# Cross-attention and a 32-expert layer on one core: the softmax division moved behind the values product, and the experts' row gathers paced and transposed by pairs

## The chip, the core and the metric

One core of a Trainium2 chip runs the whole block as one program. The metric is device time in microseconds; the kernel before takes 10040.92 us (median of three runs, 10036.34 to 10051.27). Matrix products run on TensorE (PE), vector work on VectorE (DVE), activations and copies on ScalarE (ACT), small arithmetic and indirect DMAs on GpSimd (POOL); SyncE (SP) issues the plain DMAs.

## The reference

`x` is 16 x 512 rows of 1024 numbers, `ctx` 16 x 512 rows of 256. First cross-attention with 16 query heads of 64 in 4 groups, keys and values both being `ctx`:

```python
x = x + softmax(q(layernorm(x)) @ k(ctx).T / 8) @ v(ctx) @ Wc.T + bc
```

Then a mixture of experts: each of the 8192 rows goes to 8 of 32 experts, with weights from a softmax over its 8 largest router logits:

```python
h = layernorm(x)
x = x + sum over the 8 chosen e of weight[e] * (silu(h @ gate[e]) * (h @ up[e])) @ down[e]
```

`gate` and `up` are 1024 x 384 per expert, `down` 384 x 1024. Dividing a head's probabilities by their row sum before the product with the values, or its output after it, is the same in exact arithmetic.

## The kernel before

Every float32 operand is split into a rounded high part and a low rest, and a product is made of three (high x high, high x low, low x high) matmuls. There are three stages: attention (64 tiles of 128 rows, time 80 to 3200 us), a small schedule, and the experts (144 tiles of 512 table slots).

**Attention.** A tile walks through 16 heads (steps), each engine in an order written by hand in its `tile` function. At step h PE makes `scores` of head h+3, `transpose_probs` of head h, one part of `values` of the group before, and at steps 1 to 7 `project` of the tile before (L793, 48 matmuls in all, plan in `PROJECT`). ACT copies the high part of the transposed probabilities (`copy_probs_hi`, L432) and takes `exponent` of head h+3 (L419). DVE takes `maximum` of head h+3 (L549), `invert` of head h+2 (L554), `normalise_probs` of head h+1 (L560, but on ACT for the four heads of `ACT_HEADS`, L424), and `copy_probs_lo` (L566). Steps 0, 4, 8 and 12 also end a group: ACT copies one half of the output bank (`copy_out_low`, L439), DVE adds both halves (`sum_out`, L576), and one step later ACT and DVE split the sum (`split_out_hi` L445, `split_out_lo` L580) for `project`. After `project`, DVE adds the residual (L591, steps 7 and 8) and takes statistics (L524, L528, steps 8 and 9), POOL works out the second layer norm's factors in 12 chained small operations (`factors`, L303 to L324), ACT normalises (`normalise2`, L451, step 12), PE transposes (steps 13 and 14), and PE runs the router (L822, step 15). Router results are turned into table rows two tiles later, and POOL writes the table by eight indirect DMAs per tile (`scatter`, L346). SP loads a tile's `x` (L277) and stores two results (L266, L268).

**Experts.** A tile belongs to one expert and has 512 slots; a tile with 64 or 128 and more free slots runs its products over 448 or 384 columns (`products`, L1520). The schedule puts an expert's smaller tiles first. POOL gathers the tile's rows by 16 indirect DMAs ("runs", L1285) of 128 quarter rows of 1 KB, and adds the results to the output by four indirect DMAs (L1297). The gathers of tile t are paced by PE's progress in tile t-2, the first at 11 of 21 marks of its gate and up products, and are mixed with the four scatters of tile t-2. DVE transposes the rows in eight operations (`transpose_rows`, L1398), each over all 16 runs, so the first waits for the last gather; they stand between `hidden(t-1, 0)` and `hidden(t-1, 1)` in DVE's order. `hidden` (L1421 to L1426) makes the input of the `down` products (L1513), and the last third of those waits for `hidden(t-1, 2)`. ACT and DVE split the weights into high and low parts anew for every tile (L1334, L1340, L1409, L1414). SP loads weights only where the expert changes (31 times).

Of the kernel before, what the change touches and what calls it, by code (L numbers as in the profile page):

```python
# [56 lines left out]
def moe_block(nc, x, ctx_in, Wc, bc, gate_w, gate_proj, up_proj, down_proj, out):  # L57
# [16 lines left out]
    QUARTERS = SLOT_ROWS // P  # L74
    MOST_TILES = (T * TOP_K + E * (SLOT_ROWS - 1)) // SLOT_ROWS
# [9 lines left out]

    xn_dram = nc.dram_tensor("xn_rows", (T + SLOT_ROWS, D), F32, kind="Internal").ap()
# [5 lines left out]
    with top:  # L92
# [13 lines left out]
        with attention_mem:  # L106
# [29 lines left out]
            o_sum = sb(attention_mem, "o_sum", [P, 2, P], F32)  # L136
            x2 = sb(attention_mem, "x2", [P, D], F32)
# [4 lines left out]
            row_inv = sb(attention_mem, "row_inv", [P, H], F32)  # L142
# [6 lines left out]
            VAR, ROOT, ERR, FIX, SCALE, SHIFT = range(6)  # L149
            NEWTON_STEPS = 3  # L150
            FACTOR_STEPS = 2 + 3 * NEWTON_STEPS
# [32 lines left out]
            scores_done, max_ready, exp_ready, probs_ready = sem("scores_done"), sem("max_ready"), sem("exp_ready"), sem("probs_ready")  # L184
            probs_ready_act = sem("probs_ready_act")
# [12 lines left out]
            fence = {n: sem(f"fence_{n}") for n in ("dve", "pool")}  # L198
# [12 lines left out]
            ACT_HEADS = (1, 4, 9, 13)  # L211
# [8 lines left out]
            SCATTER_HEADS = (11, 12, 13, 14, 15)  # L220
# [41 lines left out]
            def _(sp):  # L262
# [12 lines left out]
                def load_x(t):  # L275
                    wait(sp, x2_ready, 2 * (t.i - SC) + 2)
                    sp.dma_start(x_t[t.s][:, :], x_rows[bass.ds(t.i * P, P), :]).then_inc(x_in[t.s], 16)  # L277

                def tile(t):
                    load_x(t)  # L280
                    if t.back2:
                        store(t.i - 2)
                    if t.s == 2 and not (isinstance(t.b, int) and t.b == B - 1):
                        load_ctx(t.b + 1)

                load_ctx(0)
# [8 lines left out]
            def _(pool):  # L295
# [7 lines left out]
                def factors(f, mv, scale, chain, before, signal):  # L303
# [13 lines left out]
                    step(pool.tensor_scalar(column(ROOT).bitcast(I32), column(VAR).bitcast(I32), -0.5, ROOT_SEED, ALU.mult, ALU.add))  # L317
                    for n in range(NEWTON_STEPS):
                        last = n == NEWTON_STEPS - 1
                        step(pool.tensor_scalar(column(ERR), column(ROOT), column(ROOT), column(VAR), ALU.mult, ALU.mult))  # L320
# [789 lines left out]
def experts_stage(nc, sb, sem, banks, sched_row, tiles_over, xn_dram, table, gate_proj, up_proj, down_v, out, *,  # L1110
# [21 lines left out]
    with mem:  # L1132
# [190 lines left out]
        def _(act):  # L1323
# [50 lines left out]
            for c in range(DC):  # L1374
                x_hi(0, c)
# [203 lines left out]
```

## Time and profile before

| what | value |
|---|---|
| median of three runs | 10040.92 us |
| lowest, highest | 10036.34, 10051.27 us |
| the profiled execution's own time | 10032.66 us |
| its span, first to last instruction | 10030.9 us |
| mean granted TensorE clock | 0.968 |
| busy share of the span: PE, DVE, ACT, POOL | 92%, 67%, 46%, 53% |

The span leaves out the little that lies before the first and after the last instruction. Busy shares are means over two long stages that are limited in different ways, so they are read by stage, in the rows below.

### The profile page before, as it was taken

To read this page: it belongs to the slowest core of one execution; us is meant where nothing else is said; L and a number is where in the kernel's file an instruction comes from. 1 tells how busy PE (TensorE), PEld (TensorE's weight loads), DVE (VectorE), ACT (ScalarE), POOL (GpSimd) and SP (SyncE) were. 2 spreads that over 40 slices of the span, in tenths; PEclk is the share of its full clock that TensorE was granted. 3 is DMA by queue.
4 is the path that set the end of the run, shared out by engine and by line. 5 is a ranking of instruction groups with operands and counts; after the bars stand their busy time and mean duration, and the time that the engine had idled before them with its cause. 6 is when DMAs were issued, how large, how long until landed. Compare 5 with 4: busy or idle time off the path is not lost.

```text
span 10030.9 us, 164567 instructions
## 1 busy us (share of the span) xinstructions
PE 9222.8 (92%) x44592; PEld 7704.0 (77%) x44593; DVE 6705.8 (67%) x11579; ACT 4634.6 (46%) x7714; POOL 5363.2 (53%) x5081
## 2 busy tenths in 40 slices
PE   7888888888885899999999999999999999999998
PEld 5666666666664788888888888788888888888887
DVE  7888888888885556666655656566665656565555
ACT  6676677677774333333333334333333333333333
POOL 2444344444443566666655656656665656655564
PEclk8999999999997999999999999999999999999999
DMA  1111111111111455555555555556555555555554
GB/s 75 35 37 37 36 41 35 35 35 39 38 37 47 98 109 109 110 115 128 113 104 107 115 122 109 110 109 130 112 114 106 106 111 108 127 110 106 109 119 80
DMA packets 582616, 884.11 MB, mean 88 GB/s; under 512 B 321810, under 2 KB 395538, under 8 KB 582035
## 3 DMA queue, kind: packets, MB, share of 16 engines
q0 software_dynamic: 209920, 604.72, 28.9%
q1 hardware_dynamic: 372242, 274.31, 11.0%
q8 instruction: 167, 2.74, 0.1%
q14 instruction: 287, 2.34, 0.1%
HBM read 1031.23 MB, written 375.92 MB: 140 GB/s over the span
## 4 chain that ended last, share of the span: by engine, by line
PE 51%; issue 5%; DVE 4%; POOL 4%; DMA 2%; ACT 1%; POOLq 0%; DVEq 0%; SPq 0%
PE bank L1490 32%; PE bank L1513 19%; POOL xg L1285 3%; DMA xg<-xn_rows,gather_row 2%; DVE xT L1398 2%; POOL out_rows L1297 2%; DVE h_lo L1426 1%; DVE h L1421 1%; DVE h_hi L1424 1%; DVE gu_lo L1409 0%; ACT gated L1345 0%; DVE xT_lo L1403 0%; ACT rows_out L1352 0%; DVE rows_out L1433 0%; DVE gather_row L1391 0%
## 5 line engine op out<-in xcount | busy, mean ns | idle before, releaser
L1285 POOL DMA_INDIRECT xg<-xn_rows,gather_row x2304 | 2767.2, 1201 | 2326.7 <-issue 1233.3
L1490 PE MATMUL bank<-xT_hi,gu_hi 128*128 128x512 f32 (+2 forms) x6912 | 2552.6, 369 | 118.5 <-DVE xT_lo L1403 75.0
L1490 PE MATMUL bank<-xT_lo,gu_hi 128*128 128x512 f32 (+2 forms) x6912 | 2545.4, 368 | 0.0
L1490 PE MATMUL bank<-xT_hi,gu_lo 128*128 128x512 f32 (+2 forms) x6912 | 2545.4, 368 | 0.0
L1345 ACT ACTIVATE gated<-bank 128x512 f32<-128x512 f32 x432 | 258.6, 599 | 3171.9 <-PE bank L1490 3171.9
L1297 POOL DMA_INDIRECT out_rows<-rows_out,entry_now x576 | 1321.8, 2295 | 390.4 <-issue 229.1
L1490 PEld LDWEIGHTS bank<-xT_hi,gu_hi 128*128 128x128 f32 x6912 | 1299.9, 188 | 290.0 <-issue 121.4
L1513 PE MATMUL bank<-d_hi,h_hi 128*128 128x512 f32 x3162 | 1263.3, 400 | 181.7 <-DVE h_lo L1426 181.3
L1490 PEld LDWEIGHTS bank<-xT_lo,gu_hi 128*128 128x128 f32 x6912 | 1300.6, 188 | 160.7
L1490 PEld LDWEIGHTS bank<-xT_hi,gu_lo 128*128 128x128 f32 x6912 | 1300.2, 188 | 160.0
L1398 DVE STREAM_TRANSPOSE xT<-xg 128x512 f32<-128x512 f32 x1152 | 717.0, 679 | 941.4 <-DMA xg<-xn_rows,gather_row 941.4
L1513 PE MATMUL bank<-d_lo,h_hi 128*128 128x512 f32 x3162 | 1249.5, 395 | 0.0
L1513 PE MATMUL bank<-d_hi,h_lo 128*128 128x512 f32 x3162 | 1248.6, 395 | 0.0
L419 ACT ACTIVATE probs<-bank,neg_max 128x512 f32<-128x512 f32 x1024 | 704.3, 688 | 638.0 <-DVE neg_max L549 636.9
L1409 DVE TENSOR_TENSOR gu_lo<-gu_raw,gu_hi 128x2048 fp32r<-128x2048 f32 x432 | 976.4, 2287 | 30.9 <-ACT gu_hi L1334 21.9
L1433 DVE TENSOR_SCALAR rows_out<-bank,entry_now 128x512 f32<-128x512 f32 x576 | 431.1, 749 | 823.6 <-PE bank L1513 823.6
L1352 ACT ACTIVATE rows_out<-bank,entry_now 128x512 f32<-128x512 f32 x576 | 397.2, 690 | 1137.8 <-PE bank L1513 1095.0
L1421 DVE TENSOR_TENSOR h<-bank,gated 128x512 f32<-128x512 f32 x432 | 293.6, 680 | 886.5 <-ACT gated L1345 882.2
L1513 PEld LDWEIGHTS bank<-d_hi,h_hi 128*128 128x128 f32 x3162 | 604.8, 191 | 358.3 <-issue 236.6
L1334 ACT ACTIVATE gu_hi<-gu_raw 128x2048 fp32r<-128x2048 f32 x432 | 809.4, 1907 | 70.1 <-DMA gu_raw<-in_L_ffn_up_proj 62.3
L766 PEld LDWEIGHTS bank<-ident,probs 128*128 128x128 f32 x4096 | 510.3, 148 | 416.7 <-DVE probs L560 314.6
L766 PE MATMUL bank<-ident,probs 128*128 128x128 f32 x4096 | 672.9, 290 | 165.5 <-DVE probs L560 162.6
(157 smaller groups left out, 15386.0 us busy)
## 6 DMA issues: line engine op xcount, KB each, us to landing
gu_raw<-in_L_ffn_gate_proj SPq DMA_DIRECT2D x576, 384.0 KB
gu_raw<-in_L_ffn_up_proj SPq DMA_DIRECT2D x576, 384.0 KB
d_raw<-in_L_ffn_down_proj SPq DMA_DIRECT2D x144, 1536.0 KB
xg<-xn_rows,gather_row POOLq DMA_INDIRECT x2304
x_t<-in_x SPq DMA_DIRECT2D x64, 512.0 KB, 4.0
out_rows<-x SPq DMA_DIRECT2D x64, 512.0 KB, 2.7
xn_rows<-xn SPq DMA_DIRECT2D x64, 512.0 KB
entry_in<-slot_table SPq DMA_DIRECT2D x580, 4.0 KB
```

Of the source, the lines that this page charges most:

```text
L419: act.activation(probs[h % 4][:, :], S_BANK[h % 2][:, :], ACT.Exp, bias=neg_max[:, h:h + 1], accum_out=row_sum[:, h:h + 1]).then_inc(exp_r ...
L766: last = nc.tensor.transpose(PT_BANK[h % 2][:, c * P:(c + 1) * P], probs[h % 4][:, c * P:(c + 1) * P], ident[:, :])
L1285: pool.indirect_dma_start(out=xg[:, m, :], out_offset=None, in_=quarter_rows, in_offset=bass.IndirectOffsetOnAxis(ap=gather_row[:, m:m + 1 ...
L1297: pool.indirect_dma_start(out=out, out_offset=bass.IndirectOffsetOnAxis(ap=entry_now[:, q, 0:1], axis=0), in_=rows_out[:, q, :], in_offset ...
L1334: act.activation(gu_hi[:, :, :, cols], gu_raw[:, :, :, cols].rearrange("p n c m -> p c n m"), ACT.Copy).then_inc(guhi_ready, 1)
L1352: act.activation(rows_out[:, q, 0:512], D_BANK[q][0][:, :], ACT.Copy, scale=entry_now[:, q, 1:2].bitcast(F32)).then_inc(left_ready, 1)
L1398: dve.transpose(xT[:, c, :].rearrange("p (m r) -> p m r", r=QUAD), xg[:, :, c * QUAD:(c + 1) * QUAD]).then_inc(xt_ready, 1)
L1409: dve.tensor_tensor(gu_lo[:, :, :, cols], gu_raw[:, :, :, cols].rearrange("p n c m -> p c n m"), gu_hi[:, :, :, cols].bitcast(F32), ALU.su ...
L1421: dve.tensor_tensor(h[:, :], GU_BANK[2 * j + 1][:, :], gated[j % 2][:, :], ALU.mult).then_inc(h_ready, 1)
L1433: dve.tensor_scalar(rows_out[:, q, 512:1024], D_BANK[q][1][:, :], entry_now[:, q, 1:2].bitcast(F32), None, ALU.mult).then_inc(right_ready, 1)
L1490: last = nc.tensor.matmul(bank[:, 0:cols], w[:, c, n, j * P:(j + 1) * P], v[:, c, 0:cols], start=(c == 0 and w is gu_hi and v is xT_hi), s ...
L1513: last = nc.tensor.matmul(D_BANK[q][n][:, 0:cols], v[:, k, q * P:(q + 1) * P], w[:, k, n * 512:n * 512 + cols], start=(k == ks[0] == 0 and ...
```

## The change

In attention: `normalise_probs` goes from both engines, PE transposes the bare exponentials, `invert` runs once per group of four heads (at steps 2, 6, 10 and 14) and turns the four columns round with a small DVE transpose; SP stores them to DRAM by four DMAs and loads them back, spread over 64 partitions each, by two; POOL multiplies a group's `o_sum` by them (`normalise_out`) before it is split. The factors' Newton step takes two operations and not three. The eight table scatters are spread, one per head, and the query transposes move from steps 8 to 11 to steps 9 to 12. `x` is loaded two tiles ahead.

In the experts stage: a transpose takes two runs over all eight chunks, so it waits for two gathers only; the transposes are spread over the tile; the gathers are paced from 9 of 45 finer marks on, one each three marks, all ahead of the four scatters; `gate_up_lo` of two thirds moves ahead of `hidden(t-1, 2)`, and ACT's `gate_up_hi` of the same two ahead of `silu(t-1, 2)`. An expert's smaller tiles come last. SP loads gate and up together ahead of `load_rows`, and waits at a tile's end for its `down` weights.

```diff
-                def invert(i, h):
-                    dve.wait_ge(exp_ready, H * i + h + 1)
-                    dve.reciprocal(row_inv[:, h:h + 1], row_sum[:, h:h + 1]).then_inc(inverse_ready, 1)
-                def normalise_probs(i, h):
...
-                    dve.tensor_scalar(probs[h % 4][:, :], probs[h % 4][:, :], row_inv[:, h:h + 1], None, ALU.mult
-                                      ).then_inc(probs_ready, 1)
+                def invert(i, g):
+                    heads = slice(GROUP_HEADS * g, GROUP_HEADS * (g + 1))
+                    dve.wait_ge(exp_ready, H * i + GROUP_HEADS * (g + 1))
+                    dve.reciprocal(row_inv[:, heads], row_sum[:, heads]).then_inc(inverse_ready, 1)
+                    dve.wait_ge(inverse_ready, G * i + g + 1)
+                    wait(dve, inverse_stored, 64 * (G * i + g - 1))
+                    dve.transpose(inv_turned[g % 2][:, :], row_inv[:, :]).then_inc(inverse_turned, 1)
...
                 def transpose_probs(i, h):
+                    pe.wait_ge(exp_ready, H * i + h + 1)
                     wait(pe, ptlo_copied, H * i + h - 1)
...
+                def widen_inverse(i, g):
+                    n = G * i + g
+                    hold(inverse_turned, n + 1)
+                    wait(sp, inverse_wide, 32 * n)
+                    for k in range(P // BLOCK):
+                        heads = slice(BLOCK * k + GROUP_HEADS * g, BLOCK * k + GROUP_HEADS * (g + 1))
+                        sp.dma_start(inv_dram[g % 2, :, BLOCK * k:BLOCK * (k + 1)], inv_turned[g % 2][heads, :]
+                                     ).then_inc(inverse_stored, 16)
+                    hold(inverse_stored, 64 * n + 64)
+                    wait(sp, onorm_ready, n - 1)
+                    for r in range(2):
+                        sp.dma_start(inv_wide[g % 2][HEAD_DIM * r:HEAD_DIM * (r + 1), :, :],
+                                     inv_dram[g % 2].rearrange("(a two) q -> two a q", two=2)[r:r + 1, :, :].to_broadcast([HEAD_DIM, 2, P])
+                                     ).then_inc(inverse_wide, 16)
...
+                def normalise_out(i, g):
+                    n = G * i + g
+                    hold(osum_ready, 2 * n + 2)
+                    hold(inverse_wide, 32 * n + 32)
+                    hold(otlo_ready, n)
+                    pool.tensor_tensor(o_norm[:, :, :], o_sum[:, :, :], inv_wide[g % 2][:, :, :], ALU.mult
+                                       ).then_inc(onorm_ready, 1)
...
+                        step(pool.tensor_scalar(column(ERR), column(at), column(at), column(VAR), ALU.mult, ALU.mult))
+                        step(pool.tensor_scalar(column(to), column(ERR), -3.0 * grown * grown, column(at), ALU.add, ALU.mult))
...
                 def split_out_hi(i, g):
-                    act.wait_ge(osum_ready, 2 * (G * i + g) + 2)
+                    act.wait_ge(onorm_ready, G * i + g + 1)
...
-            NEXT_STATS, NEXT_NORM, NEXT_SPLIT, NEXT_QUERIES = (1, 2), 5, 6, (8, 9, 10, 11)
+            NEXT_STATS, NEXT_NORM, NEXT_SPLIT, NEXT_QUERIES = (1, 2), 5, 6, (9, 10, 11, 12)
+            SCATTERS = {7: (0,), 8: (1,), 9: (2,), 12: (3,), 13: (4,), 14: (5,), 15: (6, 7)}
```

The experts' part (POOL, DVE, ACT, SP and the schedule):

```diff
-        PACES = MC * (DC - 1)
-        GATHERS_AT_PACE = (11, 13, 15, 17, 19, 21)
-        GATHERS_BETWEEN = ((0, 9), (9, 11), (11, 13), (13, 15))
+        ROWS_AFTER = (0, 2, 5)
+        GATE_PACES, DOWN_PACES = MC * (2 * DC - 1), 2 * NH * (Q - 1)
+        PACES = GATE_PACES + DOWN_PACES
+        GATHER_AT = tuple(range(9, GATE_PACES + 1, 3)) + tuple(GATE_PACES + n for n in (2, 4, 5))
...
+            def gather(t):
+                hold(rows_made, t + 1)
+                for m in range(RUNS):
+                    pair, second = divmod(m, 2)
+                    if not second:
+                        hold(xt_ready, PAIRS * (t - 1) + pair + 1)
+                    if not (isinstance(t, int) and t < 2):
+                        hold(pace, PACES * (t - 2) + GATHER_AT[m])
...
             def tile(t):
-                for q in range(Q):
-                    gather(t, range(*GATHERS_BETWEEN[q]))
-                    scatter(t - 2, q)
-                gather(t, range(GATHERS_BETWEEN[Q - 1][1], RUNS))
+                gather(t)
+                scatter(t - 2)
...
+            def transpose_rows(t, pair):
+                dve.wait_ge(gathered[pair], 32 * (t + 1))
+                if pair == 0:
+                    wait(dve, xt_lo, DC * t)
+                dve.transpose(xT[:, :, 2 * pair * QUAD:2 * (pair + 1) * QUAD].rearrange("p c (m r) -> p m c r", r=QUAD),
+                              xg[:, 2 * pair:2 * pair + 2, :].rearrange("p m (c r) -> p m c r", r=QUAD)).then_inc(xt_ready, 1)
...
+            def tile(t):
+                rows_to_gather(t + 1)
+                transpose_rows(t, 0)
+                transpose_rows(t, 1)
+                for k in range(MC):
+                    down_lo(t - 1, k)
+                transpose_rows(t, 2)
+                transpose_rows(t, 3)
+                hidden(t - 1, 0)
+                transpose_rows(t, 4)
+                transpose_rows(t, 5)
+                hidden(t - 1, 1)
+                transpose_rows(t, 6)
+                transpose_rows(t, 7)
+                gate_up_lo(t, 0)
+                gate_up_lo(t, 1)
+                hidden(t - 1, 2)
+                right_rows(t - 1, 0)
+                gate_up_lo(t, 2)
+                for c in range(DC):
+                    x_lo(t, c)
+                    if c in ROWS_AFTER:
+                        right_rows(t - 1, 1 + ROWS_AFTER.index(c))
...
             def tile(t):
+                load_entries(t)
+                load_gate_up(t - 1)
+                load_rows(t - 2)
+                load_down(t - 1)
+                hold(d_loaded, 16 * t)
...
-            do(dve.tensor_tensor(smaller[:, :, :], index[:, :].unsqueeze(1).to_broadcast([P, 2, SCHED_COLS]),
-                                 tile_mark[:, :, :], ALU.is_lt))
+            do(dve.tensor_tensor(past[:, :, :], index[:, :].unsqueeze(1).to_broadcast([P, 2, SCHED_COLS]),
+                                 tile_mark[:, :, :], ALU.subtract))
+            do(dve.tensor_scalar(smaller[:, :, :], past[:, :, :], 0.0, None, ALU.is_ge))
```

## Rows read from the trace of the kernel before

**Rows 1.** Windows by stage: busy us per engine, then PEclk, DMA share, GB/s

```profile
80.00:3200.00 3120.00, 2648.56 (x14112) 2063.24 (x14112) 2587.36 (x6289) 2155.74 (x4627) 1257.28 (x2156) 0.95 0.11 36
3300.00:10031.00 6731.00, 6504.62 (x30168) 5585.44 (x30167) 4037.21 (x5143) 2428.84 (x3007) 4048.71 (x2846) 0.99 0.54 111
```

**Rows 2.** Groups by line of DVE, 80 to 3200 us

```profile
L560 DVE TENSOR_SCALAR probs<-probs,row_inv 128x512 f32<-128x512 f32 x762 | 382.8, 502 | 0.0
...
L554 DVE RECIPROCAL row_inv<-row_sum 128x1 f32<-128x1 f32 x1015 | 154.2, 152 | 0.0
```

**Rows 3.** Who waited for whom, 80 to 3200 us: total, times, longest

```profile
PE bank L766 <- DVE probs L560: 159.7, 247, 3.5
```

**Rows 4.** Timeline of PE through one attention tile: start us, us, [idle before]

```profile
1263.30 0.48 PE L754 MATMUL bank<-kT,qT 128*128 128x512 f32 x1
...
1268.58 0.66 PE L766 MATMUL bank<-ident,probs 128*128 128x128 f32 x4 [0.44 <-DVE probs L560]
...
1272.14 0.66 PE L766 MATMUL bank<-ident,probs 128*128 128x128 f32 x4 [0.58 <-DVE probs L560]
...
1287.12 0.40 PE L754 MATMUL bank<-kT,qT 128*128 128x512 f32 x1
...
1307.05 1.87 PE L822 MATMUL bank<-gate_sb,xn2T 128*128 128x32 f32 x16
```

**Rows 5.** Timeline of DVE, steps 8 and 9 of the same tile

```profile
1290.14 0.87 DVE L576 TENSOR_TENSOR o_sum<-bank,o_low 64x256 f32<-64x256 f32 x2 [0.59 <-ACT o_low L439]
1291.03 0.69 DVE L591 TENSOR_TENSOR x<-bank,x_t 128x512 f32<-128x512 f32 x1
...
1294.07 0.42 DVE L580 TENSOR_TENSOR oT_lo<-o_sum,oT_hi 128x256 fp32r<-128x256 f32 x1
```

**Rows 6.** Timeline of ACT, steps 9 and 12 of the same tile

```profile
1293.63 0.41 ACT L445 ACTIVATE oT_hi<-o_sum 128x256 fp32r<-128x256 f32 x1
...
1301.55 1.24 ACT L451 ACTIVATE xn<-x,ln 128x1024 f32<-128x1024 f32 x1 [0.17 <-POOL ln L324]
```

**Rows 7.** Timeline of POOL, steps 6 to 12 of the same tile

```profile
1285.40 2.44 POOL L334 TENSOR_TENSOR xq<-xn,xq 128x1024 fp32r<-128x1024 f32 x1 [0.87 <-ACT xq L398]
...
1295.76 0.24 POOL L316 TENSOR_SCALAR ln<-mv 128x1 f32<-128x1 f32 x1 [3.19 <-DVE mv L528]
...
1301.25 0.26 POOL L324 TENSOR_SCALAR ln<-mv,ln 128x1 f32<-128x1 f32 x1 [0.20 <-POOL ln L322]
```

**Rows 8.** Timeline of SP: a broadcast load in the setup, the schedule's store and load

```profile
1.95 8.37 SPq L907 DMA_DIRECT2D bias_row<-in_L_xattn_bc  x1
...
3211.50 0.38 SPq L1104 DMA_DIRECT2D tile_schedule<-sched  x1
3213.58 0.30 SPq L1106 DMA_DIRECT2D sched_row<-tile_schedule  x1
```

**Rows 9.** The page's costliest groups: busy, mean ns, idle before and its releaser

```profile
L1513 PE MATMUL bank<-d_hi,h_hi 128*128 128x512 f32 x3162 | 1263.3, 400 | 181.7 <-DVE h_lo L1426 181.3
```

**Rows 10.** Timeline of DVE and PE in two expert tiles, one stalled

```profile
4426.13 0.71 DVE L1398 STREAM_TRANSPOSE xT<-xg 128x512 f32<-128x512 f32 x1 [17.37 <-DMA xg<-xn_rows,gather_row]
...
4433.06 0.77 PE L1513 MATMUL bank<-d_hi,h_hi 128*128 128x512 f32 x1 [11.35 <-DVE h_lo L1426]
...
5079.13 0.47 PE L1513 MATMUL bank<-d_hi,h_hi 128*128 128x512 f32 x1 [0.30 <-DVE h_lo L1426]
```

**Rows 11.** Windows of the experts stage, columns as in the first group

```profile
3400.00:9900.00 6500.00, 6309.58 (x29336) 5424.36 (x29334) 3926.51 (x5004) 2359.16 (x2921) 3950.92 (x2780) 0.99 0.54 113
...
5000.00:5100.00 100.00, 99.70 (x453) 84.64 (x452) 61.47 (x75) 37.83 (x46) 58.62 (x42) 1.00 0.45 89
```

**Rows 12.** DMA queues and issues, 5216 to 5222 us, while an expert's weights load

```profile
q1 hardware_dynamic: 902, 1.31, 105.5%
...
xg<-xn_rows,gather_row POOLq DMA_INDIRECT x4
```

**Rows 13.** Timeline of POOL as an expert's weights load: a gather held up

```profile
4398.47 9.27 POOL L1285 DMA_INDIRECT xg<-xn_rows,gather_row  x1 [0.31 <-issue]
```

More of the change, by code:

```diff
@@ L136, in moe_block @@
             o_sum = sb(attention_mem, "o_sum", [P, 2, P], F32)
+            o_norm = sb(attention_mem, "o_norm", [P, 2, P], F32)
+            inv_wide = [sb(attention_mem, f"inv_wide{n}", [P, 2, P], F32) for n in range(2)]
             x2 = sb(attention_mem, "x2", [P, D], F32)
@@ L284, in tile @@
                         load_ctx(t.b + 1)
+                    for g in range(G):
+                        widen_inverse(t.i, g)
+                for n in range(2):
+                    load_x(n, n)
                 load_ctx(0)
@@ new lines, in scatter @@
+                def scatter(j, ks):
+                    if ks[0] == 0:
+                        hold(entry_ready, j + 1)
+                    for k in ks:
+                        pool.indirect_dma_start(
+                            out=table, out_offset=bass.IndirectOffsetOnAxis(ap=slot_i[:, k:k + 1], axis=0),
+                            in_=entry[:, k, :], in_offset=None, bounds_check=TABLE_ROWS - 1, oob_is_err=True,
+                        ).then_inc(table_written, 16)
+                def tile(t):
+                    for h in range(H):
+                        if h in OUT_SUM and (t.back1 or not OUT_SUM[h][0]):
+                            normalise_out(t.i - OUT_SUM[h][0], OUT_SUM[h][1])
+                        if h == 2 and t.next:
+                            factors1(t.i + 1)
+                        if h == 6 and t.next:
+                            queries_lo(t.i + 1, t.next_s)
+                        if h in SCATTERS and t.back2:
+                            hold(pthi_copied, H * t.i + h + 1)
+                            scatter(t.i - 2, SCATTERS[h])
+                        if h == 10 and t.back1:
+                            factors2(t.i - 1)
@@ L375, in _ @@
                 factors1(0)
[L376 to L377 removed]
+                queries_lo(0, 0)
                 all_tiles(pool, tile)
+                for g in (G - 2, G - 1):
+                    normalise_out(TILES - 1, g)
+                scatter(TILES - 2, range(TOP_K))
                 factors2(TILES - 1)
[L380 to L382 removed]
+                scatter(TILES - 1, range(TOP_K))
@@ L1375, in _ @@
                 x_hi(0, c)
+            for j in range(1, MC):
+                gate_up_hi(0, j)
             tile(1)
             tiles_from(act, 2, used, tile)
-            start_of(used - 1)
+            for k in range(MC):
+                down_hi(used - 1, k)
+            for j in range(MC):
+                silu(used - 1, j)
             for q in range(Q):
@@ L1387, in rows_to_gather @@
                 dve.wait_ge(entry_loaded, 16 * KQ * (t + 1))
-                wait(dve, gathered, 16 * RUNS * t)
+                for pair in range(PAIRS):
+                    wait(dve, gathered[pair], 32 * t)
                 if isinstance(t, int) and t == 0:
@@ L1516, in down @@
                                                 stop=(k == MC - 1 and v is h_lo))
+                    if k < MC - 1 and q < Q - 1:
+                        last.then_inc(pace, 1)
                 if ks[-1] == MC - 1:
```

306 lines of the change are left out of this document (117 added, 189 removed).

## The prediction

> **What bounds the kernel now.** First the windows by stage [rows 1]: attention takes 3120 us for 64 tiles, 48.8 us each, with PE, DVE and ACT busy 85, 83 and 69%, so no engine is full and the stage is bound by how the engines wait for each other. The experts take 6731 us for 144 tiles, and there PE is busy 6504.6 us, 97%: that stage is PE's, and only what makes PE wait can be won.
>
> In attention the timeline of PE shows what a tile's length is made of [rows 4]. From the router's end (1263.30) to the end of `project` (1287.12) PE runs 23.8 us almost without a break: this stretch is PE's own work plus two waits for normalised probabilities, 0.44 and 0.58 us. From 1287.12 to the next router (1307.05) PE mostly waits, 19.9 us, for a chain over the other engines. With the router's 1.9 us that makes 45.6 us, a tile that carries no keys (the others are longer). The chain's links: DVE waits at step 8 for ACT's `copy_out_low`, adds, and only then takes the residual [rows 5]; at step 9 `split_out_lo` starts at 1294.07, just behind ACT's `split_out_hi` (1293.63 and 0.41), and the last statistics follow it [rows 5, 6]; POOL's 12 chained operations take from 1295.76 to 1301.51, 5.75 us [rows 7]; ACT starts `normalise2` at 1301.55, having waited 0.17 us for them [rows 6]; transposes, copies and the router end it. The change takes its largest piece of work, 762 scalings of 502 ns [rows 2], from DVE, but few of them lie on this loop.
>
> In the experts the page's row of the down products holds nearly all of PE's idle time: 181.7 us, 181.3 of it for `h_lo` [rows 9]. The timelines show why [rows 10]: in a stalled tile DVE sits 17.37 us before the first transpose, for the last gather; `hidden` stands behind the transposes, and PE waits 11.35 us. An undisturbed tile keeps 0.30 us of that wait. After a stall the granted clock falls as well: the whole stage reads 0.99, a window without a stall 1.00 [rows 11].
>
> **The change, part by part.**
>
> Division in attention. Off DVE go 762 scalings (383 us) and three of four reciprocals (1015 of 152 ns, about 115 us) [rows 2]; off ACT the 254 others. PE then waits for `exponent`, two steps ahead, and no longer for a scaling one step ahead. On the loop this is worth: the two waits in PE's stretch, 1.02 us per tile [rows 4], 64 x 1.02 = 65 us. All such waits together are 159.7 us [rows 3], 2.5 per tile; the rest lies in steps 8 to 15, beside the chain. Tiles that carry keys make DVE later in steps 2 and 6 and so make more of the wait: I add 1 us in every fourth tile, 16 us. In the chain, DVE's step 9 gets no shorter, because `split_out_lo` waits for ACT all the same; what is removed there turns into idle time.
>
> Shorter factors. Three operations of 12 go, about 0.48 us each (5.75/12 [rows 7]), and one unchained one comes: 1.2 us sooner. But ACT was only 0.17 us from being late itself [rows 6], and the fourth query copy, moved to step 12, now stands in front of `normalise2`, where one of ACT's scalings leaves. I take 0.25 us per tile, 16 us; the ends are 0 and 1.2 us (77).
>
> POOL's product. A 128 x 1024 operation takes 2.44 us [rows 7], so 128 x 256 is estimated at 0.61 us, four per tile. The tightest is step 8's: `o_sum` ends at 1291.0 [rows 5]. POOL has then done `queries_lo` and the bias (two of 2.44 us from 1285.40 [rows 7]) and a scatter, so it is free near 1291.6, the product ends near 1292.4, and ACT wants it at 1293.63 [rows 6]. So 1.2 us of cover: cost nothing. With the cover gone ACT's split, DVE's split and the statistics behind it move by the excess, at most 0.61 us four times a tile (156 us in all).
>
> Turning the reciprocals. On DVE 256 small transposes, not shown before: between 0 and the 0.71 us of a 128 x 512 one [rows 10], nearer to the small reciprocal's 0.15; I take 0.2 us, with the self wait 0.45 at steps 2, 6, 10 and 14. At 2 and 6 PE's stretch hides it, at 10 and 14 ACT's copies do: nothing, at the worst 2 x 0.45 x 64 = 58 us. On SP, 24 DMAs more per tile. A store and the issue that depends on it are 2.1 us apart [rows 8]. Four issues of 0.38, that landing, two issues and a second landing make some 6.5 us per group, four times 26 of 45 us. The result is needed six steps, some 17 us, after it starts. The stores of `x2` and `xn2` and the loads of `x` stand behind it on SP; they move by under a tile's half, `x` comes two tiles ahead, and the residual that needs the stored `x2` out of the way comes at step 7. Nothing. Scatters one per head: the same eight issues, nothing. Attention: -65 - 16 - 16 = **-97 us**, ends 0 and -230.
>
> Experts. Gathers begin after 27 matmuls of tile t-2, not half way (0.22 us each, 453 in 100 us [rows 11]: 6 us), one each nine matmuls (2 us), and end about 39 us into it; transposes start 10 us later, in the next tile. POOL is busy 28 us per tile [rows 11], so the pace holds even in a 384-column tile (144 matmuls at three quarters of 0.22 us and 54 at 0.22, some 36 us). The 17 us wait before the transposes goes [rows 10], and `hidden` is late no more. Of 181.7 us [rows 9] the undisturbed 0.25 us in 140 tiles stays, 35: -147 us. The clock's hundredth is 63 us of 6310 [rows 11], 32 to 95 by rounding; I take -45. Moved ahead of `hidden(t-1, 2)` are two `gate_up_lo`: they fill the time in which DVE waited for the third gate product, and in a 384-column tile end about when it does; I leave 0.5 us for it within the 35. Scatters behind all gathers end some 4 us into the next tile, and their buffer is written again some 25 us later. `down` weights are held for a tile ahead: nothing. Smaller tiles last: the same products, but weights now load during a small tile (rivals). The schedule's four more operations: +1 us. Experts: **-191 us**, ends -100 and -240.
>
> The sum stands against the profiled execution's own 10032.66 us: 10032.7 - 97 - 191 = 9745. The median of three is 8 us above that execution: **9753 us**.
>
> **Rivals.**
>
> Weights too late. Gate and up now must land before the third `silu` can run on ACT. They are issued about 7 us before a tile and wanted 16 (384 columns) to 21 us into it, so 23 us at the tightest. At 1.31 MB in 6 us [rows 12], 3 MB take 14 us alone. While they load, only their queue moves (902 packets, 105.5% of the engines), though POOL issued four gathers [rows 12], and a gather is held for 9.27 us [rows 13]: the weights go first, and the gathers have the slack. If the engines were shared evenly, 28 us would be 5 late, with the two splits behind some 6 us at 31 changes of expert, 186 us lost: 9939. The Trainium skill (DMA: Bandwidth & Descriptors, section Queues, rings and completion order) says that each DMA engine takes turns between the queues that have work, packet by packet. By that rule this rival comes; rows 12 speak against it.
>
> Stalls stay. If gathers are held behind weights and scatters so that the last still lands after the next tile's first transposes are due, PE waits as now, and only attention gains: 9945.
>
> DVE was the bound. If attention followed DVE's work, 383 + 115 - 115 for what is added would come off: 9753 - 286 = 9467. Against it: DVE idles 17% of the stage [rows 1].
>
> Slower: the round trip on SP. It serves one group at a time, so it decides once four of them exceed a tile, 12 us each; against the experts' gain the whole is slower from 13 us. The nearest broadcast, `bias_row`, held SP 8.37 us [rows 8], behind 4 MB of another load; two such per group make 22 us. At half of that, 4 us each, a group takes 1.5 + 2.1 + 8 + 2.1 = 13.7 us, a tile 54.8, 6 us more than now: +385 - 191 = 10235. Against it: attention's DMA share is 0.11 [rows 1], so nothing is queued ahead.
>
> **How the numbers follow.** Chances: the forecast 0.60, late weights 0.10, stalls that stay 0.09, DVE the bound 0.08, the round trip 0.10, and 0.03 for a change that cancels out. With one part at an end and the other as taken, the forecast gives 9620 (attention -230) to 9850 (attention 0). Taking in the next two rivals, the range is 9620 to 9945, which leaves out the round trip and DVE as the bound, 0.18. About 0.2% (20 us) is what a measurement of this kernel can tell. Faster by more: 0.60 + 0.10 + 0.09 + 0.08 = 0.87, of which I keep 0.86; same 0.03; slower 0.11.
>
> **What would show it.** Right: the PE row of the down products idles under 60 us, the clock reads 1.00 in the experts; DVE's wait for gathers before the transposes is gone; no wait for probabilities stands on PE's transposes, while DVE and ACT idle more; attention ends some 100 us sooner. Wrong: idle time of `silu` or `gate_up_hi` behind the weights' DMA; POOL waiting for `inv_wide`; ACT's split waiting for POOL; or attention shorter by over 230 us.

## The result, and the profile after

The changed kernel takes 9771.9 us (median of eight runs, 9763.0 to 9775.7), the kernel before, beside it, 10029.35: ratio 0.9738, 95% interval 0.9728 to 0.9749, 257 us or 2.6% less. The forecast was 9753. The profiled execution's span is 9771.3 us, 259.6 less than before. The first product of the experts starts 117.0 us sooner (first fence and second fence, last lines), so attention, with the schedule behind it, gave 117 where the prediction had 97, and the experts 143 where it had 191. The last router alone comes 121 us sooner; the wait ahead of the first product is 4 us longer (74.50 and 70.29).

Timeline of PE before, rows that stand beside [rows 4]: routers that end attention tiles, the transposes ahead of two of them, the first expert product.

```profile
1261.58 1.89 PE L822 MATMUL bank<-gate_sb,xn2T 128*128 128x32 f32 x16
...
1302.92 0.65 PE L816 MATMUL bank<-ident,xn 128*128 128x128 f32 x4 [1.95 <-ACT xn L451]
...
1348.38 0.66 PE L816 MATMUL bank<-ident,xn 128*128 128x128 f32 x4 [1.94 <-ACT xn L451]
...
1353.65 1.87 PE L822 MATMUL bank<-gate_sb,xn2T 128*128 128x32 f32 x16
...
1401.96 1.97 PE L822 MATMUL bank<-gate_sb,xn2T 128*128 128x32 f32 x16 [0.28 <-ACT xn2T L458]
...
1455.61 1.89 PE L822 MATMUL bank<-gate_sb,xn2T 128*128 128x32 f32 x16
...
3249.70 0.66 PE L1490 MATMUL bank<-xT_hi,gu_hi 128*128 128x384 f32 x1 [70.29 <-DVE xT_lo L1403]
```

Timeline of PE after, the same tiles:

```profile
1207.68 1.97 PE L835 MATMUL bank<-gate_sb,xn2T 128*128 128x32 f32 x16
1209.49 0.48 PE L771 MATMUL bank<-kT,qT 128*128 128x512 f32 x1
...
1221.07 0.49 PE L800 MATMUL bank<-pT_hi,v 128*128 128x512 f32 x1 [0.61 <-DVE pT_lo L591]
...
1232.86 0.39 PE L771 MATMUL bank<-kT,qT 128*128 128x512 f32 x1
...
1252.21 1.97 PE L835 MATMUL bank<-gate_sb,xn2T 128*128 128x32 f32 x16
...
1292.91 0.65 PE L829 MATMUL bank<-ident,xn 128*128 128x128 f32 x4 [1.50 <-ACT xn L481]
...
1296.73 1.97 PE L835 MATMUL bank<-gate_sb,xn2T 128*128 128x32 f32 x16
...
1344.65 1.86 PE L835 MATMUL bank<-gate_sb,xn2T 128*128 128x32 f32 x16
...
1395.17 1.97 PE L835 MATMUL bank<-gate_sb,xn2T 128*128 128x32 f32 x16
...
3132.69 0.77 PE L1520 MATMUL bank<-xT_hi,gu_hi 128*128 128x512 f32 x1 [74.50 <-DVE xT_lo L1428]
```

Four tiles took 1455.61 - 1261.58 = 194.0 us and take 187.5; 16 times 6.5 is 105 of the 117 us. The four gains are 0.9, 2.1, 0.4 and 3.1 us: nearly half lies in the last, which begins a new batch of 512 rows and carries keys in steps 2 and 6 (53.65 us, then 50.52). In the tile of [rows 4], PE's own stretch went from 23.82 us (1263.30 to 1287.12) to 23.37 (1209.49 to 1232.86): the two waits of 0.44 and 0.58 us are gone, but `values` now waits 0.61 us for `pT_lo`. From there to the router 19.93 became 19.35. In the next tile the gain is 2.1 us (46.60 and 44.52), and half of it is TensorE's clock, as the windows of before show (columns as in [rows 1]):

```profile
1302.90:1305.40 2.50, 2.48 (x17) 2.21 (x18) 2.22 (x7) 2.46 (x6) 1.89 (x3) 1.00 0.67 216
1348.30:1352.10 3.80, 3.72 (x16) 3.13 (x17) 3.52 (x9) 3.29 (x8) 2.32 (x3) 0.58 0.77 247
```

Behind an idle time of 1.94 us the granted clock of that stretch stood at 0.58, mostly 1.2 GHz, and from the first transposes to the router it took 5.27 us; in the tile before it, at 1.00 (2.4 GHz), 4.13. After the change the same stretch reads 1.00 (from 1292.90 to 1295.40 us) and takes 3.82.

Windows by stage after, beside [rows 1]:

```profile
80.00:3100.00 3020.00, 2602.11 (x14088) 2063.77 (x14086) 2296.79 (x5052) 1968.54 (x4365) 1364.93 (x2162) 0.95 0.16 48
3300.00:9771.00 6471.00, 6365.86 (x29674) 5471.55 (x29672) 3967.21 (x5059) 2373.55 (x2951) 3773.02 (x2789) 0.99 0.53 114
```

In attention DVE is now busy 76% and ACT 65%, where it was 83 and 69; PE went from 85 to 86%. The stage is still one of engines that wait for each other.

The page's groups after (columns as in [rows 9]):

```profile
L1543 PE MATMUL bank<-d_hi,h_hi 128*128 128x512 f32 x3162 | 1259.1, 398 | 81.3 <-DVE h_lo L1451 81.3
...
L1354 ACT ACTIVATE gu_hi<-gu_raw 128x2048 fp32r<-128x2048 f32 x432 | 809.0, 1907 | 180.4 <-DMA gu_raw<-in_L_ffn_up_proj 171.5
...
L1423 DVE STREAM_TRANSPOSE xT<-xg 128x512 f32<-128x512 f32 x1152 | 747.0, 686 | 0.0
```

The transposes wait for no gather any more (0.0; before, 17.37 us in one stalled tile [rows 10]). But PE still waits 81.3 us for `h_lo`, and `gate_up_hi` waits 171.5 us for weights. Who waited for whom from 3300 us on (total, times, longest) says that few waits hold it:

```profile
PE bank L1543 <- DVE h_lo L1451: 75.2, 18, 7.4
```

They lie where an expert ends on a 384-column tile. Timeline of SP, ACT, DVE and PE in one such tile (it starts at 4333):

```profile
4329.46 2.11 SPq L1255 DMA_DIRECT2D gu_raw<-in_L_ffn_gate_proj  x4
...
4357.59 3.72 ACT L1354 ACTIVATE gu_hi<-gu_raw 128x2048 fp32r<-128x2048 f32 x2 [6.20 <-DMA gu_raw<-in_L_ffn_up_proj]
...
4359.53 4.55 DVE L1434 TENSOR_TENSOR gu_lo<-gu_raw,gu_hi 128x2048 fp32r<-128x2048 f32 x2 [5.03 <-ACT gu_hi L1354]
...
4366.07 0.77 PE L1543 MATMUL bank<-d_hi,h_hi 128*128 128x512 f32 x1 [4.24 <-DVE h_lo L1451]
```

Read it from the bottom: PE waits for `hidden` (it starts at 4364.01), which stands behind two `gate_up_lo`, which stand behind two `gate_up_hi`, which wait for weights issued 28.1 us earlier. The DMA queues from 4340 to 4344 us say why they take so long (packets, MB, share of 16 engines):

```profile
q0 software_dynamic: 193, 0.68, 85.2%
q1 hardware_dynamic: 189, 0.27, 21.7%
```

The gathers' and scatters' queue and the weights' queue move one packet for one, 193 against 189. A packet of the first held an engine 0.28 us (85.2% of 16 x 4 us, by 193), one of the second 0.07. The Trainium skill (DMA: Bandwidth & Descriptors, section Queues, rings and completion order) says that a DMA engine takes turns, packet by packet, between the queues that have work; the equal counts in this trace agree.

### The profile page after: what moved, and what is told of

It reads as the page before. It is cut to its first block, busy times and chain, and to the rows that moved or that the text cites. A ratio compares the mean times of both kernels' runs of the same rounds, so it can differ in the third digit from the quotient of the medians.

```text
span 9771.3 us, 171795 instructions
## 1 busy us (share of the span) xinstructions
PE 9159.7 (94%) x44592; PEld 7691.6 (79%) x44593; DVE 6405.7 (66%) x10304; ACT 4439.6 (45%) x7458; POOL 5276.0 (54%) x5081
## 4 chain that ended last, share of the span: by engine, by line
PE 59%; DMA 4%; issue 2%; DVE 1%; SPq 1%; ACT 1%; POOL 0%; DVEq 0%; ACTq 0%; POOLq 0%
PE bank L1520 38%; PE bank L1543 20%; DMA gu_raw<-in_L_ffn_up_proj 4%; SPq L1255 1%; ACT gu_hi L1354 1%; DVE gu_lo L1434 1%; ACT xT_hi L1347 0%; DVE h_lo L1451 0%; DVE h L1446 0%; DVE xT_lo L1428 0%; POOL xg L1307 0%; DVE h_hi L1449 0%; DVE xT L1423 0%; PE bank L1570 0%; DVEq L41 0%
## 5 line engine op out<-in xcount | busy, mean ns | idle before, releaser
L1319 POOL DMA_INDIRECT out_rows<-rows_out,entry_now x576 | 1133.6, 1968 | 679.7 <-DVE rows_out L1458 323.0
L1543 PE MATMUL bank<-d_hi,h_hi 128*128 128x512 f32 x3162 | 1259.1, 398 | 81.3 <-DVE h_lo L1451 81.3
L1354 ACT ACTIVATE gu_hi<-gu_raw 128x2048 fp32r<-128x2048 f32 x432 | 809.0, 1907 | 180.4 <-DMA gu_raw<-in_L_ffn_up_proj 171.5
L591 DVE TENSOR_TENSOR pT_lo<-bank,pT_hi 128x512 fp32r<-128x512 f32 x1024 | 693.8, 678 | 151.7 <-ACT pT_hi L462 148.9
L577 DVE TENSOR_REDUCE neg_max<-bank 128x1 f32<-128x512 f32 x1024 | 700.0, 684 | 93.3 <-PE bank L772 65.9
L1423 DVE STREAM_TRANSPOSE xT<-xg 128x512 f32<-128x512 f32 x1152 | 747.0, 686 | 0.0
```

Of the source, the lines that this page charges most:

```text
L577: dve.tensor_reduce(neg_max[:, h:h + 1], S_BANK[h % 2][:, :], AX.X, ALU.max, negate=True).then_inc(max_ready, 1)
L591: dve.tensor_tensor(pT_lo[g % 2][:, :, k, :], PT_BANK[h % 2][:, :].rearrange("p (c t) -> p c t", c=TC), pT_hi[g % 2][:, :, k, :].bitcast(F ...
L1319: pool.indirect_dma_start(out=out, out_offset=bass.IndirectOffsetOnAxis(ap=entry_now[:, q, 0:1], axis=0), in_=rows_out[:, q, :], in_offset ...
L1354: act.activation(gu_hi[:, :, :, cols], gu_raw[:, :, :, cols].rearrange("p n c m -> p c n m"), ACT.Copy).then_inc(guhi_ready, 1)
L1423: dve.transpose(xT[:, :, 2 * pair * QUAD:2 * (pair + 1) * QUAD].rearrange("p c (m r) -> p m c r", r=QUAD), xg[:, 2 * pair:2 * pair + 2, :] ...
L1543: last = nc.tensor.matmul(D_BANK[q][n][:, 0:cols], v[:, k, q * P:(q + 1) * P], w[:, k, n * 512:n * 512 + cols], start=(k == ks[0] == 0 and ...
```

## The experiments

Times are medians; they are held against 9771.9 us, and the ratio is to the kernel before, run beside each. That kernel read 10021.9 to 10037.2 us in the groups of runs, so a difference of a few microseconds between kernels of different groups says nothing. Each edit stands against the changed kernel unless it says otherwise.

**The two parts alone.** Against the kernel before, the first takes only the attention hunks, the second only the schedule's and the experts'.

```diff
-                        if h + 1 < H:
-                            normalise_probs(i, h + 1)
...
+                        if h in INVERT:
+                            invert(i, INVERT[h])
```

```diff
-                    gather(t, range(*GATHERS_BETWEEN[q]))
...
+                gather(t)
+                scatter(t - 2)
```

> The kernel before with the attention part of the change alone. Theory, from the two traces: the first product of the experts starts 117 us sooner after the change, so attention is worth 115 us: 9915 us, ratio 0.9885 (0.987 to 0.990). The prediction's own term of 97 us would give 9932; 'DVE was the bound' some 400 us, 9630. If the two parts of the change lean on each other, this run and the one with the experts' part alone will not add up to the whole 257 us.

> The kernel before with the experts' part of the change alone. Theory: the 144 tiles take 146 us less, the schedule in front of them a little more: 9886 us, ratio 0.9857 (0.984 to 0.987). The prediction's term of 191 us would give 9838 (0.981).

Measured 9895.4 us, ratio 0.9873 (0.9847 to 0.9899), and 9887.8, ratio 0.9867 (0.9845 to 0.9889): 127 and 134 us less than the 10021.9 beside them, each with an interval of some 25 us either way. Together 261 of 257: within that, the parts add up.

**Why the weights are late.** Three edits: gathers held until the weights have landed; an expert's smaller tiles first again; the splits of the weights behind the third `silu` and `hidden`.

```diff
                 hold(rows_made, t + 1)
+                if not (isinstance(t, int) and t < 2):
+                    hold(gu_loaded, 16 * 2 * KQ * t)
```

> The changed kernel, but GpSimd starts the gathers of a tile only when the gate and up weights then loading have landed. Theory: the load takes 28 us because gathers and scatters share the engines with it; without the gathers it lands some 18 to 20 us after its issue, ahead of the third silu, the 14 waits of 4 to 7 us for h_lo in the last tiles of an expert go, with the clock's fall behind them: 85 us less than the changed kernel, about 9687 (9670 to 9710), idle time of the down products near 20 us and of gate_up_hi under 60. Rival 1, the load is slow by itself (small packets): no change, 9760 to 9785. Rival 2, the gathers held back now come late for the next tile's transposes: slower than the changed kernel, 9790 to 9850, with DVE waiting for gathers.

```diff
-            do(dve.tensor_scalar(smaller[:, :, :], past[:, :, :], 0.0, None, ALU.is_ge))
+            do(dve.tensor_tensor(smaller[:, :, :], index[:, :].unsqueeze(1).to_broadcast([P, 2, SCHED_COLS]),
+                                 tile_mark[:, :, :], ALU.is_lt))
```

> The changed kernel with an expert's smaller tiles first again, as before. Theory: weights now load during a full tile, which wants them some 9 us later, so their 28 us are hidden: the waits in the last tiles go (85 us less), and the start loses about 20 us, since the first tile of all is a small one again: 9700 (9680 to 9730). Rival, the stalls come from small tiles as such (their shorter length for the same splits), wherever they stand: 9765 to 9800.

```diff
-                gate_up_hi(t, 0)
-                gate_up_hi(t, 1)
                 silu(t - 1, 2)
+                gate_up_hi(t, 0)
+                gate_up_hi(t, 1)
...
-                gate_up_lo(t, 0)
-                gate_up_lo(t, 1)
                 hidden(t - 1, 2)
+                gate_up_lo(t, 0)
+                gate_up_lo(t, 1)
```

> The changed kernel with gate_up_hi of two thirds behind the third silu on ScalarE, and gate_up_lo behind the third hidden on VectorE. Theory: late weights then no longer hold up the silu, so the waits of 4 to 7 us for h_lo in the last tiles of 14 experts go (85 us less); the splits now end later in every tile and cost up to 1.5 us in each of the 49 smallest ones: 9690 to 9765, the row of the down products idle under 20 us. Rival: the wait for weights moves into the next tile's first gate products instead: 9765 to 9790, with idle time of the gate products for gu_lo.

Gathers held: 9688.4 us, ratio 0.9668 (0.9647 to 0.9689), 84 less. Smaller tiles first: 9674.2, ratio 0.9655 (0.9634 to 0.9676), 98 less; it is better than expected, as the loss at the start did not come (the first expert product starts at 3125.96 us, 6.7 sooner). Splits behind: 9664.6, ratio 0.9624 (0.9608 to 0.9641), 107 less, more than expected; the wait of the gate products for `gu_lo` that its rival foresaw does not appear. The row of the down products in the three pages, and the last kernel's window from 3300 to 9600 us:

```profile
L1545 PE MATMUL bank<-d_hi,h_hi 128*128 128x512 f32 x3162 | 1244.0, 393 | 27.4 <-DVE h_lo L1453 27.4
```

```profile
L1540 PE MATMUL bank<-d_hi,h_hi 128*128 128x512 f32 x3162 | 1244.5, 394 | 11.6 <-DVE h_lo L1448 11.6
```

```profile
L1543 PE MATMUL bank<-d_hi,h_hi 128*128 128x512 f32 x3162 | 1243.2, 393 | 1.9 <-DVE h_lo L1451 1.8
```

```profile
3300.00:9600.00 6300.00, 6280.80 (x29410) 5401.62 (x29411) 3916.64 (x5024) 2334.93 (x2924) 3789.33 (x2781) 1.00 0.53 116
```

In all three most of the 81.3 us of idle time goes, and the clock in this window reads 1.00 where it read 0.99 after the change. The times fall by more than the idle time of this row does (54, 70 and 79 us); the clock is one part of the rest, which was not taken apart. So three things together make the stall: shared engines, a short last tile, and an order in which the split of weights that may be late stands ahead of work that PE waits for. Holding the gathers back shortens the load less than I thought, because scatters share the engines too. Timeline of SP and ACT with gathers held, and the queues from 4328 to 4332 and 4336 to 4340 us there:

```profile
4316.75 2.11 SPq L1255 DMA_DIRECT2D gu_raw<-in_L_ffn_gate_proj  x4
...
4342.19 3.72 ACT L1356 ACTIVATE gu_hi<-gu_raw 128x2048 fp32r<-128x2048 f32 x2 [3.53 <-DMA gu_raw<-in_L_ffn_up_proj]
```

```profile
q0 software_dynamic: 181, 0.67, 84.1%
q1 hardware_dynamic: 182, 0.27, 21.3%
...
q1 hardware_dynamic: 569, 0.82, 110.2%
```

25.4 us from issue to split instead of 28.1, not the 18 to 20 expected; with the scatters running the weights move 182 packets in 4 us, alone 569. The 2.7 us were most of the wait of 4.24. `gate_up_hi` still waits 116.5 us for weights, not under the 60 expected.

**What the division was worth.** VectorE gets back the work of the 12 scalings per tile, on a buffer that nobody waits for.

```diff
+                        if h + 1 not in (1, 4, 9, 13):
...
+                            wait(dve, idle_done, 12 * i + k)
+                            dve.tensor_scalar(idle_out[:, :], bias_row[:, 0:512], 0.5, None, ALU.mult).then_inc(idle_done, 1)
```

> The changed kernel with VectorE given back the work of the 12 scalings per tile, at their old places, but on a buffer of their own that nothing waits for (502 ns each, 384 us in all). It leaves nothing out. Theory, the gain came from waits: most of this work fits into VectorE's idle time, and only tiles that carry keys and the steps where the statistics stand pay: 20 to 80 us more, 9790 to 9850. Rival, VectorE's busy time was the bound: 300 us more or above, 10070.

9856.4 us, ratio 0.9817 (0.9794 to 0.9840): 85 more (79 by the ratios), at the upper end of the theory's 20 to 80 and far from the rival's 300. DVE is as busy as before in that stage (window from 80 to 3180 us, beside 2587.36 in [rows 1]):

```profile
80.00:3180.00 3100.00, 2665.29 (x14105) 2104.51 (x14103) 2600.32 (x5816) 1978.49 (x4366) 1395.71 (x2158) 0.93 0.16 47
```

So 394 us of work (759 operations of 520 ns in that stage), given back without any wait, brings back 85 of the 117 us. Part of it may be the clock, which reads 0.93 here and 0.95 in the stage after the change.

**Query transposes and factors.**

```diff
-            NEXT_STATS, NEXT_NORM, NEXT_SPLIT, NEXT_QUERIES = (1, 2), 5, 6, (9, 10, 11, 12)
+            NEXT_STATS, NEXT_NORM, NEXT_SPLIT, NEXT_QUERIES = (1, 2), 5, 6, (8, 9, 10, 11)
```

> The changed kernel with the four query transposes at steps 8 to 11 again. The prediction gave this move nothing, and at most a small loss (the fourth query copy stands in front of normalise2 now): undone, 9772 or 10 us less. Theory from the traces: before, TensorE's query transposes waited for the residual (98 us in 62 waits, now 13), because they write the bank that the residual reads; undone, this wait returns, 1.1 to 1.4 us in most tiles: 60 to 90 us more, 9830 to 9860, with the row of query transposes idle behind the residual.

```diff
-                        step(pool.tensor_scalar(column(to), column(ERR), -3.0 * grown * grown, column(at), ALU.add, ALU.mult))
...
+                        step(pool.tensor_scalar(column(ROOT2), column(ERR), -0.5, 1.5, ALU.mult, ALU.add))
+                        step(pool.tensor_scalar(column(SCALE if last else ROOT), column(ROOT2), column(ROOT),
+                                                scale if last else None, ALU.mult, *((ALU.mult,) if last else ())))
```

> The changed kernel with three operations per Newton step again, as before (12 chained operations). Theory: normalise2 now starts 1.04 us after the factors end, held by ScalarE's own work, so of the 1.26 us that the longer chain takes only 0.2 to 0.3 us per tile reach the router: 10 to 20 us more, 9782 to 9792 (the prediction took 16). Rival, the factors are on the path: 64 times 1.26, 80 us more, 9852.

Both edits together:

> The changed kernel with both the query transposes at steps 8 to 11 and three operations per Newton step. Longer factors alone cost 4 us, because ScalarE's query copy ahead of normalise2 was the later of two. Theory: with that copy out of the way the factors are the later one: normalise2 then starts 0.5 to 0.6 us later than with short factors, 32 to 38 us more than 9748: 9780 to 9786. Rival: the factors never count: 9748 to 9755.

Early queries: 9747.7 us, ratio 0.9706 (0.9684 to 0.9729), 24 less (in the two profiled executions the stretch from the first router to the last is 15 us shorter); my theory from the traces had the wrong sign. The wait for the residual did come back, and it did not matter. Waits of PE after, then with early queries:

```profile
PE bank L771 <- ACT probs L454: 156.1, 121, 2.4
```

```profile
PE bank L748 <- DVE x L616: 93.0, 62, 1.8
PE bank L771 <- ACT probs L454: 65.7, 61, 2.4
```

The first of the last two rows read 1.6 us after the change. The 91 us that appear in one row leave another: in this stretch PE waits for the chain anyway, here or there. What counts is ACT. Timeline of ACT and POOL after, then with early queries:

```profile
1291.05 0.60 ACT L436 ACTIVATE qT<-bank 128x512 fp32r<-128x512 f32 x1
1291.55 1.23 ACT L481 ACTIVATE xn<-x,ln 128x1024 f32<-128x1024 f32 x1
...
1290.25 0.26 POOL L356 TENSOR_SCALAR ln<-mv,ln 128x1 f32<-128x1 f32 x1
```

```profile
1284.98 1.23 ACT L481 ACTIVATE xn<-x,ln 128x1024 f32<-128x1024 f32 x1
...
1284.29 0.26 POOL L356 TENSOR_SCALAR ln<-mv,ln 128x1 f32<-128x1 f32 x1
```

After the change `normalise2` starts 1.04 us behind the factors' end, held by the query copy in front of it; with the copy a step earlier, 0.43. Longer factors alone: 9775.6 us, ratio 0.9736 (0.9713 to 0.9759), 4 more, which these runs cannot tell from nothing. Longer factors and early queries: 9780.6, ratio 0.9742 (0.9724 to 0.9759), 33 more than early queries alone, as the theory said. The last timeline row with both shows the factors as the later one:

```profile
1298.89 1.24 ACT L481 ACTIVATE xn<-x,ln 128x1024 f32<-128x1024 f32 x1 [0.38 <-POOL ln L356]
```

**The slower rival's price.** Every round trip on SP is made twice.

```diff
+                    for trip in range(2):
+                        wait(sp, inverse_wide, 64 * n + 32 * trip)
...
+                        hold(inverse_stored, 128 * n + 64 * trip + 64)
```

> The changed kernel with SyncE making every round trip of the inverses twice. In the trace one trip takes 5.5 us from its first store to the landing, so two take 11, four groups 44 of a tile's 44.5 us, with 2 us of other issues beside them. The slower rival of the prediction decides where four trips exceed a tile (11.1 us each at this length). Theory: at that edge, so between no change and 2.5 us per tile: 9772 to 9930. Wrong if SyncE's trips are already on the path: a tile longer by 5.5 us or more, 10120 and above.

10061.9 us, ratio 1.0023 (1.0012 to 1.0034): 290 more, 4.5 us per tile, beyond the 158 that I allowed and far below the 350 of a trip that already counted. Timeline of SP there:

```profile
1300.60 1.26 SPq L298 DMA_DIRECT2D inverse_sums<-inv_turned  x4
...
1306.09 1.26 SPq L298 DMA_DIRECT2D inverse_sums<-inv_turned  x4
...
1340.64 2.87 SPq L298 DMA_DIRECT2D inverse_sums<-inv_turned  x4
...
1349.98 1.26 SPq L298 DMA_DIRECT2D inverse_sums<-inv_turned  x4
```

A trip takes 5.5 us; the one behind the tile's stores and its load of `x` takes 9.3, which the expectation left out. Seven of 5.5, that one and 2 us of other issues make about 50 us, against a mean tile of 46.9 us after the change (187.5 by 4), and SP serves one trip at a time. The tiles of this run take 51.1 us on average, from the first router to the last: SP's trips set their length.

**Versions.** Both orders as before the change; then also VectorE's statistics of the next `x` out of steps 1 and 2 and into steps 13 and 14 of the tile before.

```diff
+            NEXT_STATS, NEXT_NORM, NEXT_SPLIT, NEXT_QUERIES = (1, 2), 5, 6, (8, 9, 10, 11)
...
+            do(dve.tensor_tensor(smaller[:, :, :], index[:, :].unsqueeze(1).to_broadcast([P, 2, SCHED_COLS]),
+                                 tile_mark[:, :, :], ALU.is_lt))
```

> The changed kernel with an expert's smaller tiles first and the query transposes at steps 8 to 11, both as before the change. Theory: the two gains lie in different stages and add up: 97 us (smaller tiles first) and 24 us (query transposes) less than 9772, 9651 us, ratio 0.963. Rival: they share something (the schedule's operations, the start of the experts): 9665 or more.

```diff
-                        if h in NEXT_STATS and t.next:
-                            statistics1(i + 1, t.next_s, NEXT_STATS.index(h))
+                        if h in NEXT_STATS and not (isinstance(i, int) and i >= TILES - 2):
+                            statistics1(i + 2, (t.s + 2) % SC, NEXT_STATS.index(h))
```

> The kernel with both orders as before, and VectorE's statistics of the next tile's x moved from steps 1 and 2 to steps 13 and 14 of the tile before (x is there two tiles ahead now). Theory: in the changed kernel TensorE's only wait in its own stretch is 0.61 us for the low part of the probabilities, behind VectorE's full steps 0 to 3; taking two statistics out of them removes it: up to 39 us less than the run with both orders, 9612 to 9630. Rival: the statistics now stand in front of the low parts of steps 13 and 14, ahead of the router, and give back as much: 9650 to 9680.

9660.2 us, ratio 0.9619 (0.9603 to 0.9636): 112 less of 121, so the two gains add up. With early statistics 9646.6, ratio 0.9608 (0.9591 to 0.9625): 14 less, and its four runs (9633.5 to 9650.8) all lie below the four without (9656.9 to 9660.5), though the intervals of the ratios overlap. PE's wait for the low parts there:

```profile
PE bank L802 <- DVE pT_lo L591: 65.3, 65, 2.5
```

With both orders alone this wait was 106.2 us in 121 times (after the change 106.1 in 119), so the mechanism acts, but it brings less than the 20 to 39 us expected. Both versions beat both kernels.

## Why the prediction was right and where it was wrong

**The sum** came within 19 us by luck. Attention was 20 us better and the experts 48 us worse than taken, two errors of opposite sign, so 257 us came off where 288 were forecast; and the kernel before, run beside the changed one, read 10029.35 us, 11.6 less than the median that the forecast started from.

**PE's two waits, and the key tiles (81 us): mis-sized.** The waits went, but "PE then waits for `exponent`" left out what is late next: DVE's steps 0 to 3 are full, and `values` waits 0.61 us for `pT_lo`. In the tile of [rows 4] 0.45 us is left of 1.02. Over the stage PE's wait for `pT_lo` rose from 19.4 us in 15 times to 106.1 in 119. The term for the key tiles was too small: it gave 1 us more to the one tile in four that begins a batch, and that tile got 3.1 us shorter, its three neighbours 0.4 to 2.1.

**The chain (nothing but the factors): mis-sized.** "Few of them lie on this loop" was too strong. DVE's freed time did in the main turn into idle time, as forecast (83% busy, then 76), yet over four tiles 6.5 us came off, some of it clock; VectorE's work given back costs 85 us. That VectorE was the bound is refuted all the same: 394 us of work for 85 of time.

**Factors (16 us): nearly nothing, for the reason that the prediction named and priced too low.** The fourth query copy in front of `normalise2` holds it 1.04 us behind the factors. With that copy out of the way the shorter factors are worth 33 us, behind it 4, within the noise.

**POOL's product, turning, SP's trip: right.** At step 8 the product runs from 1237.46 to 1238.20 us and ACT splits at 1239.37, 1.17 us of cover where 1.2 was forecast. A turn takes 0.21 us (0.2 taken), a trip 5.5 (6.5 taken). The list of waits names `inv_wide` for POOL (148.5 us in 64 times), the sign that was to mean wrong; but the product at 1292.37 starts right behind its sum, which ends at 1291.92, and the load named is that of a later group. The rival's mechanism holds too: with every trip made twice, four groups fill the tile, 12 to 13 us each, SP sets its length, and the whole stands at 1.0023 of the kernel before, where the prediction had it slower from 13 us a group.

```profile
1237.46 0.74 POOL L381 TENSOR_TENSOR o_norm<-o_sum,inv_wide 128x256 f32<-128x256 f32 x1
...
1239.37 0.41 ACT L475 ACTIVATE oT_hi<-o_norm 128x256 fp32r<-128x256 f32 x1
...
1291.06 0.86 DVE L601 TENSOR_TENSOR o_sum<-bank,o_low 64x256 f32<-64x256 f32 x2 [0.59 <-ACT o_low L469]
...
1292.37 0.73 POOL L381 TENSOR_TENSOR o_norm<-o_sum,inv_wide 128x256 f32<-128x256 f32 x1 [1.86 <-DMA inv_wide<-inverse_sums]
```

**Gathers and transposes: right.** DVE's wait is gone (941.4 us for gathers in the page before, 0.0 after).

**Experts, 147 and 45 us: the step that failed is "the weights go first".** It rested on 6 us in which only the weights' queue moved [rows 12], and that held only for the start of a burst of gathers. POOL issued the first of these at 5217.35 us and their queue moved nothing before 5224; in all 31 such loads of the kernel before, the first packet came 6.9 to 7.2 us behind the issue, where with no load under way it came 1.7 us behind (median of 139). What holds it back no run here shows. But it does not last. From 5222 to 5226 us both queues move in the kernel before, the weights' queue 332 packets and the gathers' queue these:

```profile
q0 software_dynamic: 82, 0.26, 17.7%
```

After the change scatters and gathers are already under way when the load begins. With both at work they take turns, the load lasts 28.1 us, just the "28 us would be 5 late" of the rival that had a chance of 0.10, and PE loses up to 7.4 us, though in 18 waits and not at 31 changes of expert. That rival was priced at 186 us; the run with the splits behind wins back 107. Idle time fell by 100 us and not by 147, the clock's window stayed at 0.99, and `gate_up_hi` waits 171.5 us for weights where it waited 62.3 before: two signs of "right" missing and one of "wrong" present. "They fill the time in which DVE waited" was the other half of the error: the two splits were moved ahead of work that PE waits for, and undoing that alone gives 107 us.

**Still open:** VectorE's work given back costs 85 of attention's 117 us, and the query move took 24 away. If the two simply add to the rest, 56 us are left, and what they are made of (waits for scalings, the clock) was not taken apart. Nor was a kernel run with the splits behind and the early queries together.

## What to carry to other kernels

Do not put work that waits for a transfer ahead of work that the bound engine waits for, however much idle time it seems to fill: in an in-order queue its worst case is everyone's. Read how two DMA queues share the engines over the whole transfer and in packets, and see what is already under way when the transfer starts: here the queue of small packets lost to the one of large packets (0.27 MB against 0.68 in 4 us) as they took turns. Where two waits end within a microsecond of each other, removing one is worth the gap between them; price the other one before counting the gain.

## What the hardware showed that was not expected

Two queues, both at work, shared the engines one packet for one, though their packets differ in size: 193 and 189 packets, but 0.68 and 0.27 MB. A burst of gathers that starts while weights load moves its first packet 7 us behind the issue, 1.7 without a load. And in the kernel before, two neighbouring attention tiles ran the same products with the same two waits (1.40 us ahead of a query transpose, 1.95 and 1.94 ahead of the transposes), and the granted clock behind the second read 1.00 in one and 0.58 in the other. Their other waits differ (the first has one more, 1.18 us ahead of a transpose of probabilities at 1296.56), and in the second the clock had been low once already, 0.52 from 1338.5 to 1342 us, where the first read 1.00. What told them apart no run here shows.
